# Final combination with four load buffers and three ScalarE-weighted results, and a buffer of its own for the last pair's rows

### Which function is being tuned?

```python
diff = x[:, :, None, :] - keys
logits = -jnp.sum(diff * diff, axis=-1) + jnp.einsum('bld,ed->ble', x, rw) + rb
topv, topi = jax.lax.top_k(logits, 4)
w = jax.nn.softmax(topv, axis=-1)
hidden = jax.nn.gelu(jnp.einsum('bld,efd->blef', x, w1) + b1, approximate=False)
exp_out = jnp.einsum('blef,edf->bled', hidden, w2) + b2
sel = jnp.take_along_axis(exp_out, topi[..., None], axis=2)
x = _layernorm(x + jnp.sum(w[..., None] * sel, axis=2), axis=-1)
```

### Which lines change?

`last_pay` is a second row buffer, used by the last pair alone, so that its rows and the weights behind them on the queue no longer wait for the sends of the pair before. On VectorE the slots of the last but one pair are sorted ahead of the last batch's gating, and GpSimd interleaves that pair's sends with the last norm and the last pair's routing. In the combination there are four load buffers in place of two, ScalarE weights three of the four results and VectorE one, TensorE sums four parts, and VectorE's order for a chunk becomes: statistics of the chunk before, accumulation of this one, normalisation of the chunk before.

```diff
-SCALED = 2
+SCALED, AHEAD = 3, 4
...
+        last_pay = carve(RT, ROW)
+        last_pay_i = carve(RT, TOP).bitcast(mybir.dt.int32)
...
-        y_k = [carve(TPC, TOP, D) for _ in range(2)]
+        y_k = [carve(TPC, TOP, D) for _ in range(AHEAD)]
...
             sp.dma_start(e_cst, r_v[:, TILES * TOP + EXPERTS:]).then_inc(e_loaded, 16)
-            fill_x(LAST)
+            sp.dma_start(last_pay[:, :, D + SLOTS:], r_v[:, RT * TOP * LAST:RT * TOP * (LAST + 1)].rearrange("p (t k) -> p t k", k=TOP)
+                         ).then_inc(pay_x, 16)
+            sp.dma_start(last_pay[:, :, 0:D], x_tok[:, RT * LAST:RT * (LAST + 1), :]).then_inc(pay_x, 16)
...
             def load_next(c, j):
                 wait_apart(sp, acc_step, TPC * (TOP - SCALED) * (c + 1))
                 wait_apart(sp, scaled, SCALED * TPC * (c + 1))
-                load_results(c + 2, j)
+                load_results(c + AHEAD, j)
...
             load_next(0, 0)
-            load_next(1, 1)
-            with sp.Fori(1, CHUNKS // 2 - 1) as cp:
-                for j in range(2):
-                    load_next(2 * cp + j, j)
-                    store(2 * cp + j - 2, j)
-            for c in range(CHUNKS - 4, CHUNKS):
+            with sp.Fori(0, CHUNKS // AHEAD - 2) as cq:
+                for j in range(1, AHEAD + 1):
+                    load_next(AHEAD * cq + j, j % AHEAD)
+                    store(AHEAD * cq + j - 1, (j - 1) % 2)
+            for c in range(CHUNKS - 2 * AHEAD + 1, CHUNKS - AHEAD):
+                load_next(c, c % AHEAD)
+                store(c - 1, (c - 1) % 2)
+            for c in range(CHUNKS - AHEAD - 1, CHUNKS):
                 store(c, c % 2)
...
-            def sort_slots(r):
+            def sort_slots(r, rows=pay, reused=True):
...
-                if not (isinstance(r, int) and r == 0):
+                if reused and not (isinstance(r, int) and r == 0):
                     wait_apart(dve, sent, PER_PAIR * r)
                 for i in range(RT):
-                    last = nc.vector.max(pay[:, i, D:D + SLOTS], slot1[:, i, :])
+                    last = nc.vector.max(rows[:, i, D:D + SLOTS], slot1[:, i, :])
...
+            sort_slots(LAST - 1)
             gated(BATCH - 1, 1, 1)
             residual(BATCH - 1)
             normalise(BATCH - 1)
-            sort_slots(LAST - 1)
...
-            sort_slots(LAST)
+            sort_slots(LAST, last_pay, False)
...
+            def step_of(c, j4, load, stores):
+
+                statistics(c - 1, (j4 + 1) % 2)
+                accumulate(c, j4, load)
+                normalise(c - 1, (j4 + 1) % 2, stores)
+
             accumulate(0, 0, 1)
-            accumulate(1, 1, 1)
-            statistics(0, 0)
-            with dve.Fori(1, CHUNKS // 2) as cp:
-                normalise(2 * cp - 2, 0, cp)
-                accumulate(2 * cp, 0, cp + 1)
-                statistics(2 * cp - 1, 1)
-                normalise(2 * cp - 1, 1, cp)
-                accumulate(2 * cp + 1, 1, cp + 1)
-                statistics(2 * cp, 0)
-            normalise(CHUNKS - 2, 0, CHUNKS // 2)
+            with dve.Fori(0, CHUNKS // AHEAD - 1) as cq:
+                for j in range(1, AHEAD + 1):
+                    step_of(AHEAD * cq + j, j % AHEAD, cq + 1 + j // AHEAD, 2 * cq + 1 + (j - 1) // 2)
+            for c in range(CHUNKS - AHEAD + 1, CHUNKS):
+                step_of(c, c % AHEAD, c // AHEAD + 1, (c - 1) // 2 + 1)
             statistics(CHUNKS - 1, 1)
             normalise(CHUNKS - 1, 1, CHUNKS // 2)
...
+            EARLY = 4
+            find_rows(LAST - 1)
+            for n in range(EARLY):
+                send(n // TOP, n % TOP)
             pool.wait_ge(k_var, TPB * BATCH)
             rsqrt(pool, TPB, k_eps, BATCH, k_rstd)
-            find_rows(LAST - 1)
+            for n in range(EARLY, 2 * EARLY):
+                send(n // TOP, n % TOP)
+            below_largest(LAST)
+            for n in range(2 * EARLY, 2 * EARLY + 1):
+                send(n // TOP, n % TOP)
+            find_mask(LAST)
+            masked_weight(LAST)
+            send(2, 1)
+            store_weight(LAST)
+            send(2, 2)
+            count_mask(LAST)
+            for n in range(2 * EARLY + 3, RT * TOP):
+                send(n // TOP, n % TOP)
+            find_rows(LAST, last_pay, last_pay_i)
             for i in range(RT):
                 for k in range(TOP):
-                    send(i, k)
-            below_largest(LAST)
-            find_mask(LAST)
-            masked_weight(LAST)
-            store_weight(LAST)
-            count_mask(LAST)
-            find_rows(LAST)
-            for i in range(RT):
-                for k in range(TOP):
-                    send(i, k)
+                    send(i, k, last_pay, last_pay_i)
```

More of the change, by code:

```diff
@@ L421, in post_ln_stack @@
         y_sent = [sem(f"results_sent{j}") for j in range(QUAD)]
-        yk_loaded = [sem(f"results_loaded{j}") for j in range(2)]
+        yk_loaded = [sem(f"results_loaded{j}") for j in range(AHEAD)]
         acc_step = sem("combined_steps")
@@ L610, in load_results @@
                 sp.dma_start(y_k[j].rearrange("p t k d -> p t (k d)"), res_v[:, bass.ds(TPC * c, TPC), :]).then_inc(yk_loaded[j], 16)
-            for j in range(2):
+            for j in range(AHEAD):
                 load_results(j, j)
@@ L1326, in experts_act @@
             gate_v = gate_k.rearrange("p t k -> p (t k)")
[L1327 to L1330, removed]
+            with act.Fori(0, CHUNKS // AHEAD) as cq:
+                for j in range(AHEAD):
+                    c = AHEAD * cq + j
+                    act.wait_ge(yk_loaded[j], 16 * (cq + 1))
                     act.wait_ge(z_full, c + 1)
@@ L1333, in experts_act @@
                         for i in range(TPC):
-                            nc.scalar.activation(y_scaled[j][:, k, i, :], y_k[j][:, i, TOP - SCALED + k, :], ACT.Copy,
+                            nc.scalar.activation(y_scaled[j % 2][:, k, i, :], y_k[j][:, i, TOP - SCALED + k, :], ACT.Copy,
                                                  scale=gate_v[:, bass.ds(TOP * (TPC * c + i) + TOP - SCALED + k, 1)]
@@ L1834, in experts_dve, with accumulate @@
             KEPT = TOP - SCALED
-            def accumulate(c, j, load):
-                dve.wait_ge(yk_loaded[j], 16 * load)
+            def accumulate(c, j4, load):
+                j = j4 % 2
+                dve.wait_ge(yk_loaded[j4], 16 * load)
                 dve.wait_ge(z_full, c + 1)
@@ L1844, in accumulate @@
                             dve.wait_ge(acc_step, TPC * KEPT * c + TPC * (k - 1) + i + 1)
-                        nc.vector.scalar_tensor_tensor(z[j][:, i, :], y_k[j][:, i, k, :],
+                        nc.vector.scalar_tensor_tensor(z[j][:, i, :], y_k[j4][:, i, k, :],
                                                        gate_v[:, bass.ds(TOP * (TPC * c + i) + k, 1)], before,
@@ L2021, in count_mask, with find_rows, send @@
                 nc.gpsimd.tensor_tensor(mask_sum, mask_sum, mask_new, ALU.add).then_inc(side_step, 1)
-            def find_rows(r):
+            def find_rows(r, rows=pay, rows_i=pay_i):
                 wait_apart(pool, route_step, ROUTE * (r + 1))
-                nc.gpsimd.tensor_scalar(pay_i, pay[:, :, D:D + TOP], -1.0, None, ALU.add).then_inc(side_step, 1)
+                nc.gpsimd.tensor_scalar(rows_i, rows[:, :, D:D + TOP], -1.0, None, ALU.add).then_inc(side_step, 1)
                 pool.wait_ge(pay_x, 32 * (r + 1))
                 wait_apart(pool, side_step, SIDE * (r + 1))
-            def send(i, k):
-                nc.gpsimd.indirect_dma_start(gathered, bass.IndirectOffsetOnAxis(pay_i[:, i, k:k + 1], 0), pay[:, i, :], None,
+            def send(i, k, rows=pay, rows_i=pay_i):
+                nc.gpsimd.indirect_dma_start(gathered, bass.IndirectOffsetOnAxis(rows_i[:, i, k:k + 1], 0), rows[:, i, :], None,
                                              bounds_check=ALL_TILES * P - 1, oob_is_err=False).then_inc(sent, 16)
```

### What does the profiler show before the change?

The page is one execution under the profiler, slowest core; times in us unless marked ns, Lnnn a source line. Parts: engine busy times, 40 slices in busy tenths (PEclk is TensorE's granted clock), DMA queues, the critical chain, the costliest instruction groups (busy, mean ns, idle before and its releaser), DMA issues. The chain is left out here.

```text
span 3382.8 us, 64067 instructions
## 1 busy us (share of the span) xinstructions
PE 2865.5 (85%) x18011; PEld 2230.4 (66%) x18106; DVE 2342.9 (69%) x4679; ACT 1929.9 (57%) x4840; POOL 1657.9 (49%) x1454
## 2 busy tenths in 40 slices
PE   6998898898889999967888888888887299999975
PEld 4666666666668888855666656565655299999961
DVE  3566666666632432437999999899999477777767
ACT  3556656656654543527777777767675055555543
POOL 1112111111133553526698889888898444444431
PEclk9889999999999999989999999999999599999987
DMA  9233333333100000003434343343433522222236
GB/s 241 66 86 86 86 86 86 86 86 86 29 1 1 0 0 0 0 13 152 157 129 167 133 160 138 139 158 135 165 128 124 157 65 63 64 65 64 65 100 182
DMA packets 269494, 317.41 MB, mean 94 GB/s; under 512 B 31951, under 2 KB 238811, under 8 KB 261120
## 3 DMA queue, kind: packets, MB, share of 16 engines
q1 hardware_dynamic: 252544, 281.58, 26.8%
q0 software_dynamic: 16896, 35.17, 3.1%
HBM read 193.36 MB, written 115.97 MB: 91 GB/s over the span
## 5 line engine op out<-in xcount | busy, mean ns | idle before, releaser
L903 PE MATMUL ps<-arena,cst 128*128 128x256 f32 x2048 | 522.3, 400 | 129.3 <-DVE arena L1549 128.5
L1992 POOL TENSOR_TENSOR arena<-arena 128x1024 f32<-128x1024 f32 x256 | 603.0, 2359 | 31.9 <-DVE ps L1539 22.1
L1539 DVE TENSOR_TENSOR_SCAN ps<-ps,arena 128x1024 f32<-128x1024 f32 x256 | 585.2, 2286 | 10.4 <-ACT ps L1259 5.2
L903 PEld LDWEIGHTS ps<-arena,cst 128*128 128x128 f32 x2048 | 392.4, 197 | 243.3 <-DVE arena L1549 173.6
L1320 ACT ACTIVATE arena<-ps,arena 128x128 f32<-128x128 f32 x1088 | 311.6, 370 | 299.9 <-PE ps L1022 299.9
L2135 POOL DMA_INDIRECT results<-arena x272 | 275.3, 1012 | 314.1 <-DVE arena L1802 193.5
L1259 ACT ACTIVATE ps<-arena 128x255 f32<-128x255 f32 x1024 | 426.0, 462 | 0.8
L1902 POOL TENSOR_TENSOR qT<-arena 128x512 fp32r<-128x512 f32 x64 | 81.5, 1274 | 573.6 <-ACT arena L1087 573.6
L1093 ACT ACTIVATE arena<-ps,arena 128x128 f32<-128x128 f32 (+1 forms) x1024 | 347.4, 430 | 21.0 <-DVE arena L1375 21.0
L1022 PE MATMUL ps<-arena 128*128 128x128 f32 x2176 | 294.1, 278 | 40.7 <-DVE arena L1778 38.9
L1375 DVE TENSOR_REDUCE arena<-ps 128x4 f32<-128x512 f32 (+1 forms) x256 | 245.0, 957 | 107.7 <-PE ps L681 98.9
(11 more groups left out here) (215 smaller groups left out, 5326.3 us busy)
## 6 DMA issues: line engine op xcount, KB each, us to landing
arena<-bc_rows SPq DMA_DIRECT2D x64, 2048.0 KB, 9.7
gathered<-arena SPq DMA_DIRECT2D x130, 560.0 KB, 7.7
arena<-gathered SPq DMA_DIRECT2D x272, 70.0 KB, 1.8
arena<-results SPq DMA_DIRECT2D x16, 1024.0 KB, 5.6
results<-arena POOLq DMA_INDIRECT x272
arena<-L_attn_x SPq DMA_DIRECT2D x32, 128.0 KB, 2.2
x_tok<-arena SPq DMA_DIRECT2D x32, 128.0 KB, 2.0
late<-x_tok SPq DMA_DIRECT2D x16, 256.0 KB, 2.7
```

The source lines that it names most:

```text
L903: last = nc.tensor.matmul(y_ps[h], ident, hc[q % RING_OUT][:, s, :], start=False, stop=quad == QUADS - 1 and s == SG - 1)
L1539: nc.vector.tensor_tensor_scan(dA_ps[q % 2].rearrange("p s l -> p (s l)"), dA_ps[q % 2].rearrange("p s l -> p (s l)"), dBu[q % RING_IN].re ...
L1992: nc.gpsimd.tensor_tensor(dBu[q % RING_IN], b_all[j][:, SG * quad:SG * (quad + 1), :], du_s[:, h, :].unsqueeze(1).to_broadcast([P, SG, SEQ ...
```

### How long did it take before?

| what | value |
|---|---|
| time, median of 3 runs | 3384.65 us (3374.97 to 3384.77) |
| profiled execution: its time, span | 3384.67 us, 3382.8 us |
| busy share: PE, DVE, ACT, POOL | 85%, 69%, 57%, 49% |
| 2655 to 2679 us: DMA share, rate | 1.04, 328 GB/s |
| 2700 to 2720 us (expert loop): granted TensorE clock | 1.00 |
| last slots' results sent; first results loaded | 3268.42 us; 3270.61 us |
| normalisations of three chunks start at | 3305.20, 3311.57, 3317.76 us |
| 3297.09 to 3377.00 us: PE, DVE, ACT busy | 47.77, 58.60, 28.38 us |
| the same stretch: granted clock, DMA share, rate | 0.81, 0.63, 189 GB/s |
| one accumulation of a chunk (VectorE, 4 instructions) | 1.13 us |
| weighting of two results of a chunk (ScalarE, 8 instructions) | 2.44 us |

### Faster or slower?

The kernel now needs 1.0% less time.

The changed kernel takes 3347.74 us (median of 4 runs, 3335.5 to 3352.08) against 3384.71 us before (4 runs, 3374.97 to 3398.07). The ratio is 0.9899 with a 95% interval of 0.9866 to 0.9932, some 34 us (23 to 45).

The account below looks back on a forecast made before the run. VectorE's chain and DMA were to bound the combination, and the sends the experts' start. Gains of 20 and 16 us sum to 36 us, giving 3348 us, between 3334 and 3364.

Parts of the forecast that it names:

- 20 us in the combination: Combination of 16 chunks: 23 us gained over 15 chunks, less some 3 us while the clock is still low.
- 16 us ahead of the experts: Sends of the last two pairs: the last ends at about 2669, slots load at 2671 to 2672, 16 us sooner.
- this chain: VectorE in the combination: 4.35 us to the normalisation's end plus two 1.13 us accumulations in series; 4.4 us after the change.
- equally close bounds: Combination: VectorE's chain 4.4 us a chunk; DMA also 4.4 us for 1.31 MB at an estimated 300 GB/s.
- This term: Combination: a chunk falls from 6.3 to 4.75 us, 15 x (6.3 - 4.75) = 23 us gained.
- The allowance for the start: Start of the combination: some 3 us taken off the 23 us gain while the clock is still low.
- two wrong steps: Ahead of the experts: the last send lands 2 to 3 us after its end; the sends then set the start.
- The rival: Combination: TensorE stays at half clock, a chunk takes 7.9 us, 25 us lost, kernel about 3394 us; slower got 0.04.

### Why was the prediction right?

Predicted were 3348 us, a gain of 36 us from 20 us in the combination and 16 us ahead of the experts; measured were 3347.74 us, ratio 0.9899. The total is nearer than its parts deserve. Compared stretch by stretch, the profiles show 41.7 us gained (25.9 in the combination, 15.8 ahead of the experts), and the profiled runs differ by 9.1 us in code that did not change. That the median fell within 0.3 us of the forecast is luck.

**Main cause, the combination.** From the issue of its first load to the end it takes 86.3 us where it took 112.2, and with this half alone the kernel took 0.9922 of the time before (0.9898 to 0.9945), some 26 us less. Before, VectorE did the statistics of a chunk, waited for GpSimd's reciprocal root, normalised and accumulated twice, 6.13 us a chunk; in 15 chunks it stood 22.4 us at the root. The prediction named this chain as the bound and put the remaining accumulation into the wait, and the trace agrees: the wait fell to 3.0 us and a chunk to 4.23 us. The new order and the four load buffers are the larger part: with them, but only two results weighted by ScalarE as before, the combination took 95.2 us, so 17.0 us come from those and 8.9 us from the third result.

**Mis-sized: the chunk.** The prediction had VectorE and DMA as equally close bounds, 4.4 us each, and took 4.75 us for the two together; it also put 6.3 us for the chunk before, which measured 6.13. This term measured 15 x (6.13 - 4.23) = 28.5 us where 23 had been put. The DMA engines were as near their limit as it said: while loads ran they were busy 0.98 of the time at 312 GB/s. But they cost nothing on top: a chunk took 4.22 us on average while loads ran and 4.24 after the last of them, no engine waited for a load, and VectorE waited 1.6 us in all for stores. Loads that take 7.2 us to land do no harm when they are issued four chunks ahead. The allowance for the start was right in size: the first normalisation comes 18.3 us after the first load where it came after 15.8, 2.5 us against the 3 allowed. In both kernels TensorE's first matmuls there ran at half its clock (0.50), and the three scaled results of the first chunk took it 4.98 us, where two had taken 3.71.

**Left out: what the four buffers do.** The prediction gave them no part. With two in place of four and all else as changed, the combination took 114.0 us, more than the 112.2 before the change. A load then waits for the accumulation two chunks back, which in the new order stands behind statistics, which stand behind TensorE and ScalarE of the chunk between; this ring measured 19.2 us for three chunks. So the time is right only because the change brought the buffers along.

**Ahead of the experts: right sum, two wrong steps that cancel against a gain not foreseen.** From the last scan of the state-space stage to the first slots copied it is 61.4 us where it was 77.2, and with this half alone the kernel took 0.9955 of the time before (0.9935 to 0.9975), some 15 us less; 16 had been forecast. But the load of the slots came 12.1 us sooner (58.9 against 71.0 us after the last scan), not 16. First, the forecast let the last of GpSimd's sends (the indirect DMAs that order the rows by expert) land 2 to 3 us after it was issued. The load of the slots, which waits for that, came 5.6 us after the send's end, since the weights were on their way then; with the sends in the old order, after the weights had landed, it came after 2.8. Second, it took the sends alone as what sets the start. The weights, forecast to be done 46 us after the last scan, were copied at 58.1, 3.3 us ahead of the slots. With the sends reordered but the last pair's rows and the weights made to wait as before, the stretch took 72.2 us; with both early but the sends in the old order, 68.9. Both are needed. The 3.7 us that make up the sum lie behind the load: before, slots and bias landed late behind the weights, and the first slots were copied 6.2 us after their load was issued; now it is 2.5 us.

The Trainium skill, Trainium Kernel Development and Optimization, section Key Constraints, says that DMAs from SyncE's and GpSimd's queues run on the same 16 engines and interleave. The 5.6 against 2.8 us agree with it: a send on a queue of its own still lands later beside the weights.

**A small loss not foreseen.** Four sends now stand ahead of the last norm's root on GpSimd, and with them a pause of 3.17 us whose cause is open. The root starts 13.0 us after the last scan instead of 8.7, and the weights, which come behind that norm, start at 19.4 us where the prediction had about 13. With those sends behind the root the weights started at 14.3 us. Whether fewer early sends would end the stretch sooner was not tried.

**The rival did not come.** It had TensorE stay at half clock (1.2 GHz) and a chunk take 7.9 us. The granted clock was 1.00 from 3281 to 3340 us, with TensorE 87% busy, where it had been 0.81 with the engine 60% busy. With two load buffers, where TensorE stood idle for want of loads, it was 0.83 over the combination, and the three scaled results of one chunk took it 5.45 us in place of 2.84.

Open: the new order of VectorE was not run with the old count of buffers and two weighted results, so the 17.0 us are not divided between order and buffers. In the old order the buffers alone should have given next to nothing, since VectorE's waits there were all but 0.2 us for the root; this is argued from the trace, not run.

### What carries over to other kernels?

Read the wait in the middle of the bounding engine's chain (here 1.5 us a chunk at GpSimd's root) and put independent work of the next chunk into it; work beyond the length of the wait counts again (a second accumulation of 1.13 us made the chunk 0.71 us longer). Before shortening a pipelined loop, follow the whole ring from the release of a load buffer to its next release, through every engine: a ring that was hidden at 6.1 us a chunk becomes the bound at 4.2, and more load buffers are then part of the gain. Where two streams (rows and weights) must both be ready, moving one alone brings part of the gain only. Read the DMA share over the part of a stage in which loads run: with the last chunks, whose loads were done, it was 0.82 here, while loads ran 0.98. With 1.31 MB a chunk, a chunk much below some 4.1 us (an estimate from 312 GB/s at 0.98) would need fewer bytes first.

### What did the runs show that I had not expected?

- Two load buffers cost 27.7 us in the changed combination (114.0 against 86.3), though a load landed in 5.7 us and a chunk would take 4.2. The Trainium skill, DMA: Bandwidth & Descriptors, section Anatomy of one DMA, puts a DMA issued from GpSimd at about 2 us plus its bytes at 436 GB/s, which makes an estimate of 4.4 us for this load of 1.05 MB. These loads, issued from SyncE, measured 5.6 us before and 7.2 us beside the denser traffic after; the measurements decide here.
- The last scan of the unchanged part started at 2602.7 to 2632.2 us in eight traces, 29.5 us apart, nearly as much as the gain. The stretches behind it that run the same code agreed to about 2.5 us. The longer runs were those with the lower mean granted clock: in 19 runs of the kernel before, from 3373.21 us at 0.952 to 3407.12 us at 0.940. What lowers the clock in some runs was not looked into.
- GpSimd's third send of the last pair but one waits for nothing that the profile shows, for 3.17 us after the change and 3.62 us before. Its cause was not looked into.
